# Reordered opening and reordered end of phase 1 and of the chunk scan, with the transposed fourth power of A made in the last pair

## What was changed

The power copies go from VectorE to ScalarE; gathers of a tile are issued two tiles ahead in place of three, so that four fewer stand before the second rstd, and D is added four tiles behind in place of eight. The opening's small products and powers stand in another order, and the fourth square of A is transposed in the last pair, in another bank. The split gated values have two buffers. In the last pair the carried states are made in a bank of their own and added by VectorE, and the pair's token outputs are computed in four pieces between the products of the chunk scan. Phase 2's first token products are issued in two halves. The diff is cut to its core.

```diff
-D_LAG = 8
+D_LAG = 4
...
-        vT = sb("vT", [P, 2, KD, COLS], F32R, phase1)
+        vT = sb("vT", [P, 2, 2, KD, COLS], F32R, phase1)
...
+        up_tok = up_ps[:, 0:2, :].rearrange("p b (g n) -> p b g n", n=DIM)
...
             gather(0, first_rows)
-            gather(1, [gathered[1]] * GROUPS, 0, 2)
+            gather(1, [gathered[1]] * GROUPS, 0, 3)
             rstd_of(0)
-            gather(1, [gathered[1]] * GROUPS, 2, 4)
+            gather(1, [gathered[1]] * GROUPS, 3, 4)
             pool.sem_inc(rows_in, 1)
             gather(2, [gathered[0]] * GROUPS)
...
-                if j + 3 == STEPS - 3:
+                if j + 2 == STEPS - 3:
                     pool.wait_ge(fflo_set, 2)
-                if j + 3 < STEPS:
-                    gather(j + 3, [gathered[(j + 1) % 2]] * GROUPS)
+                if 0 < j < STEPS - 2:
+                    gather(j + 2, [gathered[j % 2]] * GROUPS)
...
-            for j in range(STEPS - D_LAG, STEPS):
+            for j in range(STEPS - D_LAG, STEPS - 2):
                 add_d(j)
             pool.wait_ge(lomax_set, FF_PARTS + 1)
             pool.partition_all_reduce(lo_all[:, :], lo_max[:, FF_PARTS:], P,
                                       bass.bass_isa.ReduceOp.max).then_inc(loall_set, 1)
-
-            with pool.Fori(STEPS, 2 * STEPS) as n:
+            add_d(STEPS - 1)
+
+            rstd_of(STEPS)
+            rstd_of(STEPS + 1)
+            add_d(STEPS - 2)
+            with pool.Fori(STEPS + 2, 2 * STEPS) as n:
                 rstd_of(n)
...
+            def last_carried():
+
+                pe.wait_ge(act_set, 2 * STEPS - 1)
+                pe.wait_ge(slo_set, 2 * PAIRS - 2)
+                for m in range(KD):
+                    product(up_ps[:, m, :], a2t, m, sT).then_inc(s_done, 1)
...
             def even_step(i):
                 ug(2 * i + 1, 0)
                 if not inside(i, 1, PAIRS):
-                    power_plain(3, st_ps[:, 1])
-                if inside(i, 0, PAIRS - 1):
-                    transposes(2 * i + 2)
-                ug(2 * i + 1, 1)
+                    power(2, st_ps[:, 1])
+                    ug(1, 1)
+                    pe.wait_ge(mixlo_set, 3)
+                    power_plain(2, st_ps[:, 0])
+                    transposes(2)
+                    pe.wait_ge(act_set, 3)
+                    power(3, up_ps[:, 0])
+                else:
+                    if inside(i, 0, PAIRS - 1):
+                        transposes(2 * i + 2)
+                    else:
+                        power_plain(3, xt_ps[:, 0])
+                    ug(2 * i + 1, 1)
+                    if not inside(i, 0, PAIRS - 1):
+                        power(4, xt_ps[:, 1])
                 even_states(i)
...
             def odd_step(i):
+                if not inside(i, 1, PAIRS):
+                    pe.wait_ge(pow_set, 7)
                 if inside(i, 0, PAIRS - 1):
                     ug(2 * i + 2, 0)
                 outputs(i)
-                if not inside(i, 0, PAIRS - 1):
-                    power_plain(4, up_ps[:, 1])
                 if inside(i, 0, PAIRS - 1):
                     ug(2 * i + 2, 1)
-                else:
-                    power(5, up_ps[:, 2])
                 if inside(i, 1, PAIRS):
                     odd_states(i)
-                if inside(i, 0, PAIRS - 1):
-                    pe.wait_ge(y_added, 2 * i + 2)
-                    transposes(2 * i + 3)
-                else:
-                    power_plain(5, up_ps[:, 3])
+                pe.wait_ge(y_added, 2 * i + 2)
+                transposes(2 * i + 3)
                 if inside(i, 1, PAIRS):
                     carried_states(i)
                 else:
                     odd_states(i)
+            def late_output(b, g):
+
+                n = 0
+                for k in range(KD):
+                    for ws, rs in SPLIT:
+                        c = (2 * b + g) * P
+                        mm = pe.matmul(tok_ps[:, b, g, :], vT[:, 0, ws, k, c:c + P], cbt[:, rs, k, :],
+                                       start=n == 0, stop=n == KD * len(SPLIT) - 1)
+                        n += 1
+                if g == 1:
+                    mm.then_inc(y_done, 1)
+
             power(0, st_ps[:, 0])
+            pe.wait_ge(ident_set, 1)
+            power_plain(0, st_ps[:, 1])
             pe.wait_ge(ld_mix, 32)
             small(up_ps[:, 2, :], raw[:, 6], raw[:, 0]).then_inc(mix_done, 1)
-            pe.wait_ge(ident_set, 1)
-            power_plain(0, st_ps[:, 1])
+            power(1, st_ps[:, 0])
+            transposes(0)
             small(up_ps[:, 3, :], raw[:, 6], raw[:, 5]).then_inc(mix_done, 1)
-            transposes(0)
-            power(1, st_ps[:, 0])
             pe.wait_ge(wlo_set, 2)
             ug(0, 0)
-            power_plain(1, st_ps[:, 1])
             pe.wait_ge(mixlo_set, 2)
             ug(0, 1)
-            power(2, st_ps[:, 0])
             transposes(1)
-            power_plain(2, st_ps[:, 1])
-            power(3, st_ps[:, 0])
-            small(st_ps[:, 1, :], raw[:, 1], raw[:, 5]).then_inc(mix_done, 1)
-            pe.wait_ge(mixlo_set, 3)
+            power_plain(1, st_ps[:, 1])
+            small(st_ps[:, 0, :], raw[:, 1], raw[:, 5]).then_inc(mix_done, 1)
             even_step(0)
             odd_step(0)
             with pe.Fori(1, PAIRS - 1) as i:
                 even_step(i)
                 odd_step(i)
             even_step(PAIRS - 1)
+            power_plain(4, xt_ps[:, 0])
+            last_carried()
+            odd_states(PAIRS - 1)
             pe.wait_ge(act_set, 2 * STEPS)
-            power(4, up_ps[:, 0])
-            odd_step(PAIRS - 1)
+            power(5, up_ps[:, 2])
             def boundary(bank, matrix, state, cols, count):
...
+            power_plain(5, up_ps[:, 3])
+            late_output(0, 0)
             outer(0)
-            power_plain(6, up_ps[:, 1])
+            power(6, up_ps[:, 2])
             outer(1)
-            power(7, up_ps[:, 3])
+            power_plain(6, up_ps[:, 3])
+            late_output(0, 1)
             outer(2)
+            power(7, up_ps[:, 2])
+            late_output(1, 0)
             outer(3)
+            late_output(1, 1)
             pe.wait_ge(zero_set, 1)
             pe.wait_ge(early_set, 1)
-            boundary(xt_ps[:, 0], m16, lambda k: start_i[:, k, 0, :], HALF, len(STRIDES) + 1)
+            boundary(st_ps[:, 1], m16, lambda k: start_i[:, k, 0, :], HALF, len(STRIDES) + 1)
...
-            pe.wait_ge(startlo_set, INNER)
-            pe.wait_ge(y_added, 2 * PAIRS)
-            true_outputs(0, False)
+            for b in range(INNER):
+                pe.wait_ge(startlo_set, b + 1)
+                tokens(sT, cat, yt_done, up_tok, (b,))
             true_states(st_ps, sT)
...
+            power_out(0, 0, st_ps[:, 0])
             act.wait_ge(ld_mix, 32)
             w_hi(ct, raw[:, 5])
+            power_out(0, 1, st_ps[:, 1])
+            act.wait_ge(pow_set, 1)
+            w_hi(a2t, powers_of_a[1][0])
...
+            power_out(1, 0, st_ps[:, 0])
...
-                if odd:
-                    act.wait_ge(y_done, 2 * i + 2)
-                elif inside(i, 1, PAIRS):
-                    act.wait_ge(bv_done, 2 * i)
+                if inside(i, 1, PAIRS):
+                    act.wait_ge(bv_done if odd else y_done, 2 * i)
                 for m in range(KD):
                     act.wait_ge(v_set, 2 * j + m + 1)
-                    act.activation(vT[:, HI, m, :], v[:, m, :], ACT.Copy).then_inc(vhi_set, 1)
+                    act.activation(vT[:, int(odd), HI, m, :], v[:, m, :], ACT.Copy).then_inc(vhi_set, 1)
...
+                if not inside(i, 1, PAIRS):
+                    power_out(2, 0, st_ps[:, 1])
+                    power_out(2, 1, st_ps[:, 0])
+                    x_hi(2)
+                    gates(1, 1)
+                    power_out(3, 0, up_ps[:, 0])
+                else:
+                    if inside(i, 0, PAIRS - 1):
+                        act.wait_ge(ug_done, 4 * i + 4)
+                        x_hi(2 * i + 2)
+                    else:
+                        power_out(3, 1, xt_ps[:, 0])
+                    gates(2 * i + 1, 1)
+                    if not inside(i, 0, PAIRS - 1):
+                        power_out(4, 0, xt_ps[:, 1])
...
-            odd_step(PAIRS - 1)
-            act.wait_ge(s_done, 2 * PAIRS - 2)
-            for m in range(KD):
-                act.activation(s_end[:, m, :], st_ps[:, m, :], ACT.Copy).then_inc(send_set, 1)
-
-
+            v_hi(STEPS - 1, True, PAIRS - 1)
+            power_out(4, 1, xt_ps[:, 0])
+            bv_copy(PAIRS - 1)
+            power_out(5, 0, up_ps[:, 2])
             act.preload_act_table(ACT.Silu)
+            power_out(5, 1, up_ps[:, 3])
+            power_out(6, 0, up_ps[:, 2])
+            power_out(6, 1, up_ps[:, 3])
+            power_out(7, 0, up_ps[:, 2])
...
+            first_stats(0)
+            first_stats(1)
             w_lo(1, wut, raw[:, 2])
```

(158 more changed lines are left out.)

5 lines of the change are left out of this document (removed).

## The computation

```python
h = take(W.T, x)                             # x: 16 x 512 tokens, W: 256 x 50257
n = layernorm(h)
u = gelu(n @ W_u.T + b_u) * sigmoid(n @ W_g.T + b_g)
s_t = s_{t-1} @ A.T + u_t @ Bm.T             # per sequence, s_0 = 0, width 256
h = h + (s_t @ Cm.T + D)                     # for every t
n = layernorm(h)
h = h + (silu(n @ wg.T) * (n @ wu.T)) @ wd.T # wg, wu, wd: int32 / 127, hidden 768
```

## Baseline

| What | Value |
|---|---|
| Time, median of 3 runs | 615.93 us (615.34 to 616.63) |
| The profiled execution's own time | 614.81 us |
| Its span in the profile | 613.0 us |
| TensorE busy | 583.7 us, 95% |
| VectorE, ScalarE, GpSimd busy | 423.6, 238.4, 165.8 us |
| Chain that ended last, by engine | TensorE 87%, VectorE 5%, GpSimd 2% |
| Granted clock of TensorE, 30 to 35 and 35 to 40 us | 0.62 and 0.69 |
| Granted clock, 40 to 240 us | 1.00 |
| Granted clock, 240 to 260 us | 0.91 |
| GpSimd, from one gather's start to the next | 1.25 us (16 gathers before rstd of tile 1) |

### Its profile

The page is one execution under the profiler, slowest core; times in us unless marked ns, Lnnn a source line. Parts: engine busy times, 40 slices in busy tenths (PEclk is TensorE's granted clock), DMA queues, the critical chain, the costliest instruction groups (busy, mean ns, idle before and its releaser), DMA issues.

```text
span 613.0 us, 9735 instructions
## 1 busy us (share of the span) xinstructions
PE 583.7 (95%) x3288; PEld 505.8 (83%) x3288; DVE 423.6 (69%) x875; ACT 238.4 (39%) x415; POOL 165.8 (27%) x200
## 2 busy tenths in 40 slices
PE   6789999999999998699999999999999999999996
PEld 4668788888887787589889889988988998998885
DVE  3665776786788943576776777777777777777753
ACT  3224554654454421133433433442443343334342
POOL 5753365677833962100000000000000000000000
PEclk9979999999999999889999999999999999999999
DMA  5361221221200001010010010010020010010001
GB/s 182 86 208 49 71 84 41 83 68 41 96 8 26 35 0 69 1 35 1 34 70 0 34 68 29 6 68 34 0 68 34 0 68 34 11 57 34 34 17 56
DMA packets 11764, 29.78 MB, mean 49 GB/s; under 512 B 2400, under 2 KB 5088, under 8 KB 11744
## 3 DMA queue, kind: packets, MB, share of 16 engines
q1 hardware_dynamic: 8672, 21.14, 9.5%
q0 software_dynamic: 3072, 8.39, 4.6%
HBM read 16.94 MB, written 12.58 MB: 48 GB/s over the span
## 4 chain that ended last, share of the span: by engine, by line
PE 87%; DVE 5%; POOL 2%; issue 2%; ACT 1%; DVEq 0%; DMA 0%; ACTq 0%; POOLq 0%
PE up_ps L574 29%; PE st_ps L589 15%; PE up_ps L363 11%; PE xt_ps L384 10%; PE st_ps L363 9%; PE xt_ps L373 4%; PE xt_ps L363 3%; DVE xn L854 1%; POOL hres L299 1%; PE st_ps L523 1%; PE up_ps L393 1%; DVE vT L875 1%; PE st_ps L393 1%; PE st_ps L384 1%; POOL rstd L309 1%
## 5 line engine op out<-in xcount | busy, mean ns | idle before, releaser
L574 PE MATMUL up_ps<-xT,w_ff 128*128 128x512 f32 x768 | 191.3, 393 | 0.0
L574 PEld LDWEIGHTS up_ps<-xT,w_ff 128*128 128x128 f32 x768 | 138.9, 188 | 25.8
L786 ACT ACTIVATE work<-up_ps 128x512 f32<-128x512 f32 x96 | 57.6, 600 | 177.1 <-PE up_ps L574 177.1
L1054 DVE TENSOR_TENSOR work<-up_ps,work 128x512 f32<-128x512 f32 x96 | 66.2, 689 | 70.5 <-ACT work L786 70.5
L307 POOL TENSOR_SCALAR var_eps<-mv 128x4 f32<-128x4 f32 x32 | 7.5, 234 | 364.2 <-DVE mv L834 357.3
L589 PEld LDWEIGHTS st_ps<-w_ff,hT 128*128 128x128 f32 x768 | 98.0, 188 | 4.1
L589 PE MATMUL st_ps<-w_ff,hT 128*128 128x256 f32 x768 | 100.6, 280 | 0.0
L363 PE MATMUL up_ps<-xT,w 128*128 128x512 f32 x384 | 95.7, 398 | 3.2 <-DVE xT L861 1.7
L363 PEld LDWEIGHTS up_ps<-xT,w 128*128 128x128 f32 x384 | 71.0, 188 | 20.0 <-issue 2.5
L299 POOL DMA_INDIRECT hres<-table,idx x64 | 72.2, 1129 | 19.0 <-issue 17.8
L1046 DVE TENSOR_TENSOR hT<-work,hT 128x512 fp32r<-128x512 f32 x96 | 65.6, 684 | 2.1 <-ACT hT L793 0.6
(11 more groups left out here) (97 smaller groups left out, 584.7 us busy)
## 6 DMA issues: line engine op xcount, KB each, us to landing
out<-hres SPq DMA_DIRECT2D x16, 512.0 KB, 2.6
bv_dram<-bv SPq DMA_DIRECT2D x8, 512.0 KB, 2.6
s_in<-bv_dram SPq DMA_DIRECT2D x8, 512.0 KB, 4.0
hres<-table,idx POOLq DMA_INDIRECT x64, 2.9
hres<-w_gate SPq DMA_DIRECT2D x1, 768.0 KB, 4.5
hres<-w_up SPq DMA_DIRECT2D x1, 768.0 KB, 7.4
raw<-w_down SPq DMA_DIRECT2D x1, 768.0 KB, 8.2
raw<-a_t SPq DMA_DIRECT2D x1, 256.0 KB, 2.7
```

The costliest lines, as they stand in the source:

```text
L574: mm = pe.matmul(up_ps[:, 2 * (m % 2) + side, :], w_gu[:, ws, k, c:c + P], xT[:, rs, k, :], start=n == 0, stop=n == KD * len(parts) - 1)
L786: act.activation(silu[:, m % 2, :], up_ps[:, 2 * (m % 2), :], ACT.Silu, scale=SCALE).then_inc(silu_set, 1)
L1054: dve.tensor_tensor(hid[:, m % 2, :], up_ps[:, 2 * (m % 2) + 1, :], silu[:, m % 2, :], ALU.mult).then_inc(hid_set, 1)
```

## Measured

The edit saved 3.0% of the run time.

The kernel after the change takes 596.8 us (median of 4 runs, 595.81 to 598.18) against 615.63 us before in the same comparison; the ratio is 0.9695 with a 95% interval of 0.9665 to 0.9725. The profiled execution took 596.54 us, with a span of 594.7 us. TensorE is busy 575.6 us (97%), VectorE 412.4, ScalarE 244.8, GpSimd 167.7 us, and the chain that ended last is 93% TensorE.

The account below looks back on a forecast made before the run. The pairs, and nearly phase 2, were taken as bounded by TensorE, which waits at the two ends; 8.5 us from the opening and 7.5 us from the end made 16 us off 615.9: 600 us, range 596 to 607.

Parts of the forecast that it names:

- The opening: Start of the kernel up to the first pair: closed waits, avoided half clock, earlier first tile and other steps, 8.5 us.
- The first tile: Opening: the first tile was to come earlier, about 1 us.
- The second rstd: Opening, GpSimd: rstd of tile 1 starts near 20.5 us instead of 27.39, as four gathers move behind it.
- mostly: Opening, TensorE: the waits of 2.37, 1.26 and 1.41 us should mostly close.
- The clock's share: Opening: without the idle gap, most of the half clock should not come, about 2.5 us in all.
- The last pair and the scan: End of phase 1: 4 to 4.5 us go ahead of the boundary products, whose chain grows about 1.5 us; net 3 us.
- The scan's growth: End of phase 1: last pair's outputs fill waits among boundary products, so that chain becomes TensorE's, about 1.5 us longer.
- The pairs: Between opening and last pair: bounded by TensorE, busy without gaps, and keeping their work.
- The losing way that the forecast named: Every pair: power copies and earlier D additions delay VectorE and TensorE over 2 us, clock falls elsewhere; 618 us, slower 0.04.
- Behind the scan: After the scan into phase 2: 2.5 us from halved token products, about 1 from first rstd, about 1 from clock.
- the first rstd: Phase 2: leaving its loop takes about 1 us off the wait that ends with the 2.96 us gap.
- a firmer clock: Phase 2, behind its first rstd: a firmer clock gives about 1 us.

## Review

### Why the prediction was right

The forecast was 600 us with a range of 596 to 607 us; 596.8 us was measured. TensorE was named as the limit with its waits at the two ends, and that is where most of the time came from: of 18.3 us between the spans of the two traces, 8.55 us were gained up to the first pair's `even_states` (the first product for its states) and 9.75 us behind it. The mechanism was right; some of its terms were not, and part of the closeness is luck, as told below.

**The main cause.** In the opening the second tile's rstd stood on GpSimd behind sixteen gathers; with twelve ahead it started at 22.49 us in place of 27.39, and TensorE no longer waited 2.37 us for the tile. With this order of gathers alone in the old kernel the time was 610.8 against 615.2 us and `even_states` came 5.08 us earlier. With the old gathers in the new kernel it was 603.8 against 596.8 us and 6.42 us later. So the gathers' order is worth 4.3 us alone and 7.0 us in the new kernel, of 18.8 us in all, the largest share that runs show. The rest of the opening's changes, TensorE's new order and ScalarE's copies, are worth 2.1 us without the gathers' order and 3.5 us behind it, where they close waits of 1.71 and 1.80 us.

**The opening, forecast 8.5 us, measured 8.55.** The sum was right, but two of its steps were not. The first tile was to come about 1 us earlier; its transposes started at 16.60 us against 16.22 before, and TensorE waited 3.11 us for them. The second rstd was to start near 20.5 us; it started at 22.49 us, since GpSimd, done with its gathers, still waited 0.78 us for VectorE's statistics. That was early enough: all four waits between the first transposes and `even_states` closed, 5.96 us (0.92, 2.37, 1.26 and 1.41), where "mostly" of the last three had been counted. The clock's share was seen rightly: the squaring behind the gap took 3.78 us before and 1.89 us after. Part was given back when half the clock appeared at 15 to 20 us (granted clock 0.66): from the first transposes to `even_states` it was 22.96 us here, and 21.91 to 21.93 us in three executions whose wait for the first tile was shorter. So the match to 0.1 us is luck; errors of over 1 us cancel in it.

**The last pair and the scan, forecast net 3 us, measured 4.1.** This is the term that was mis-sized. The way from the last pair's `even_states` to the first scan product shrank by 7.18 us. Of that, 1.20 us went back into a longer scan and 1.90 us into two small pieces of work that now stand in the pairs (a squaring, and a transposed power that came from the opening), which leaves 4.08 us. The gain on this way is, beside the moved squaring, the outputs of about 3 us, a transposed power, and two waits of 0.78 and 1.17 us, which the forecast did not add up. With the carried states put back into the shared bank the second of them returned as 1.18 us. The scan's growth was forecast as 1.5 us from the outputs put into it, but it does not come from them: with the outputs taken out, it took 14.06 us against 14.21, and 13.01 before the change. The pieces fill waits for VectorE's sums and ScalarE's copies of powers.

**The pairs, not priced, 0.95 us.** The forecast took their time as fixed. The steady pairs did stay at 24.08 us, but the second buffer for the split gated values removed a wait of 0.63 us in the seventh pair, and the way from its start to the next pair got 0.83 us shorter but for the work added. With the buffer's waits put back, and D added eight tiles behind, this wait of 0.63 us returned. Another 0.12 us came from the first pair. The losing way that the forecast named, delays of over 2 us in every pair, did not come. A small part of it shows without the second buffer: with its waits put back and D still added early, two pairs were 1.67 and 1.99 us longer.

**Behind the scan, forecast 4.5 us, measured 4.7.** From the last scan product to `true_states` (phase 2's first product for the states) 2.57 us were gained (2.5 forecast): the wait of 2.17 us became 0.75, and the token products took 3.5 us in two halves against 4.30. From there to the first transposes of phase 2 it was 0.87 us, forecast about 1, where the first rstd now stands outside its loop. No run undid one of these two changes alone, so both are read from the traces. In the chain of waits before the change, with start, duration and what it was spent on, the line ahead of the first rstd is 0.97 us long:

```profile
258.01 0.02 POOLq L225
258.03 0.97 issue
259.00 0.25 POOL var_eps L307
```

In the chain after the change it is 0.12 us:

```profile
241.82 0.02 POOLq L226
241.84 0.12 issue
241.96 0.27 POOL var_eps L308
```

With the old loop and the new gathers this line was 2.15 us long, so its length differs from program to program or run to run; outside the loop it was 0.12 us in all six traces.

From the first transposes of phase 2 on, 1.3 us were gained where 1 us was forecast from a firmer clock. This is luck for the most part. Up to the first feed-forward product it was 0.41 us, and the clock was not firmer there (0.70 at 245 to 250 us, against 0.82 to 0.83 at 260 to 270 before). From there to the last group of products nothing was gained, and the last 0.90 us lie behind it, where executions with the same end differ by up to 1.5 us.

### What to carry to other kernels

Look at what stands ahead of the first small result on the engine that issues transfers: the rstd of 1.3 us waited for gathers of tiles that nobody needed yet, at 1.25 us each. Where a serial chain of small products leaves TensorE waiting, put independent products in pieces between its links, and take the work off the way in front of the chain; here the trace shows 2.7 us for it, the medians only 1.0 us with overlapping ranges. When a helper engine's work is moved earlier, look for VectorE instructions that it slows, and for the buffers that decide when the two meet and whether TensorE feels it.

### What was not expected of the hardware

The clock of the opening differs from run to run. Five profiled executions have the same program up to the first pair's `even_states`, and reach it at 39.56, 39.04, 41.11, 38.27 and 38.75 us, 2.8 us apart. Of these, 2.5 us lie behind the start of the first tile's transposes. The slowest had half the clock behind its wait for the first tile (the run with the single-buffer waits), in the table of windows:

```profile
15.00:20.00 5.00, 3.32 (x12) 3.06 (x13) 3.46 (x8) 1.20 (x2) 3.89 (x5) 0.56 0.19 52
20.00:25.00 5.00, 5.00 (x18) 3.95 (x18) 4.01 (x15) 0.60 (x1) 3.34 (x5) 0.76 0.26 79
```

In the fastest of them the small products ahead of that wait took twice as long (a group of eight 3.62 us in place of 1.89, though the table of windows has 1.00 there), and that cost nothing, since the wait took it up: it was 0.75 us long there and 3.13 us in the slowest. Such a spread is larger than what the last two changes at the end of phase 1 are worth, so those are told by distances in the trace and not by medians.

GpSimd's additions of D slowed one VectorE instruction with two inputs in SBUF from 0.73 to 3.34 us, more than the 2.81 us that the additions themselves lasted. This was so where the additions began 0.04 us before it. In the changed kernel, where they began 0.43 us before it, it took 0.94 us, and the additions 3.34 us.
